# A down product in float16 halves instead of float32, in a transformer layer with experts

### What does this kernel compute?

```python
B, S, D, H, E = 16, 512, 128, 16, 64            # x is (16, 512, 128), float32
# attention on layernorm(x): causal, softmax, heads @ Wo, + its input, layernorm, gamma, beta
x = x + attention(layernorm(x))
# experts on layernorm(x): 32 experts of width 64, the 8 best of each token
logits = h @ gate_w.T
top_w, top_idx = top_k(softmax(logits), 8)       # top_w divided by its sum
comb = sum(one_hot(top_idx, 32) * top_w[..., None], axis=1)
for guw, dw, w_e in experts:
    g, u = split(h @ guw.T, 2)
    acc = acc + (u * silu(g) @ dw.T) * w_e[:, None]
x = x + acc
```

### What does the change do?

The weighed activations of a unit are split as every other operand is: ScalarE copies `a32` to a float16 `a_hi`, GpSimd subtracts it and writes `a_lo`, and three float16 matmuls stand for the float32 one. The two buffers of either half alternate. The ring slot of `a32` is free once `a_lo` is written. The down weights are split at the start as two more parts of 1024 columns, through the room of the score operands; `wd32` is gone. VectorE's second multiplication scales by 2^-8, and the last factor undoes that. `chosen` and `exm` lie in bank XB instead of SBUF. The lists of all engines are set anew: the loop's body begins at another point of the batch, and the order within it differs.

```diff
+UNIT_SHIFT = 2.0 ** -8
-PARTS = 9
+PARTS = 11
...
-        wd32 = sb("wd32", [P, EP, D], F32)
...
+        def down_part(k):
+
+            return QKV[:, 3072 + 8192 * k:4096 + 8192 * k]
...
+        SPLIT += [(WD, 1024 * k, 1024) for k in range(2)]
...
+        a_hi = sb("a_hi", [P, 2, S], F16)
+        a_lo = sb("a_lo", [P, 2, S], F16)
...
+        chosen, exm = (bank[XB][:, at:at + C * NE].rearrange("p (c e) -> p c e", c=C) for at in (P, 2 * P))
...
+                if m == 0 and q == 6:
+                    sp.wait_ge(w_lo_done, PARTS)
...
-                wait(sp, down_mm, p * EP + j - RING + 1)
+                wait(sp, a_lo_done, p * EP + j - RING + 1)
...
-                pe.wait_ge(a32_done, m * EP + j + 1)
-                mm(bank[XB][:, :], wd32[:, j, :], a32[:, j % RING, :], j == 0, j == EP - 1).then_inc(down_mm, 1)
+                if m == 0 and j == 0:
+                    pe.wait_ge(w_lo_done, PARTS)
+                pe.wait_ge(a_lo_done, m * EP + j + 1)
+                product(bank[XB][:, :], wh(WD, j * D, D), wl(WD, j * D, D), a_hi[:, j % 2, :], a_lo[:, j % 2, :],
+                        j == 0, j == EP - 1).then_inc(down_mm, 1)
...
+            def unit_high(p, j):
+                act.wait_ge(a32_done, p * EP + j + 1)
+                wait(act, down_mm, p * EP + j - 1)
+                copy(a_hi[:, j % 2, :], weighed(p, j)).then_inc(a_hi_done, 1)
...
-                dve.tensor_tensor(su[:, j % SU_SLOTS, :], bank[b][:, :], su[:, j % SU_SLOTS, :], ALU.mult).then_inc(su_done, 1)
+                dve.scalar_tensor_tensor(unit(p, j), bank[b][:, :], UNIT_SHIFT, unit(p, j),
+                                         ALU.mult, ALU.mult).then_inc(su_done, 1)
...
+            def unit_low(p, j):
+                pool.wait_ge(a_hi_done, p * EP + j + 1)
+                pool.tensor_tensor(a_lo[:, j % 2, :], weighed(p, j), a_hi[:, j % 2, :], ALU.subtract).then_inc(a_lo_done, 1)
...
-                second_inverse(n - 1); p_low(n, 3); p_low(n, 4); p_low(n, 5); weigh_unit(n - 1, 0); p_low(n, 6)
-                weigh_unit(n - 1, 1); p_low(n, 7); weigh_unit(n - 1, 2); split_maxima(n + 1, 0); weigh_unit(n - 1, 3)
...
+                p_low(n, 5); input_inverse(n + 2); p_low(n, 6); weigh_unit(n - 1, 0); keep_h(n + 1); weigh_unit(n - 1, 1)
+                unit_low(n - 1, 0); p_low(n, 7); weigh_unit(n - 1, 2); unit_low(n - 1, 1); weigh_unit(n - 1, 3); p_low(n, 8)
...
```

More of the change, by code:

```diff
@@ L46, in prob_col, with layer @@
     return {0: c * P, 1: 512 + (c - 1) * P, 2: 1024 + (c - 2) * P, 3: 896}[t]
-def layer(nc, x, wq, wk, wv, wo, gamma, beta, gate, gate_up, down, ident_c, mask_c, future_c, units_c, out):
+def layer(nc, x, wq, wk, wv, wo, gamma, beta, gate, gate_up, down, ident_c, mask_c,
+          future_c,
+          units_c, out):
     with ExitStack() as ctx:
@@ L64, in layer @@
         KA, KB, QA, QB = (score_ops[:, n] for n in range(4))
-        WCOLS = [D * 8, D * 8, D * 8, D * 8, EP * 2 * P, NE]
-        WQ, WK, WV, WO, WGU, WG = range(6)
+        WCOLS = [D * 8, D * 8, D * 8, D * 8, EP * 2 * P, NE, EP * D]
+        WQ, WK, WV, WO, WGU, WG, WD = range(7)
         NW = len(WCOLS)
@@ L119, in layer @@
         combT, yT = late[0:NE, :], late[:, :].rearrange("p (c d) -> p c d", c=C)
-        logits, dropped, chosen, shifted, ex, exm, comb = (
-            sb(name, [P, C, NE], F32) for name in ("logits", "dropped", "chosen", "shifted", "ex", "exm", "comb"))
+        logits, dropped, shifted, ex, comb = (
+            sb(name, [P, C, NE], F32) for name in ("logits", "dropped", "shifted", "ex", "comb"))
         top8 = sb("top8", [P, C, TOPK], F32)
@@ L146, in layer @@
         REST_SCALED = len(REST) + 7
+        REST_SCALED += 1
         W_LANDED = [16] * 6
+        W_LANDED += [32]
         def columns(w):
@@ L160, in score_bank, with unit, weighed @@
             return (S0, S1)[(h + u) % 2]
+        def unit(p, j):
+            return su[:, j % SU_SLOTS, :]
+        def weighed(p, j):
+            return a32[:, j % RING, :]
         def by_chunk(k):
             return bank[k][:, :].rearrange("p (c d) -> p c d", c=C)
+        chosen, exm = (bank[XB][:, at:at + C * NE].rearrange("p (c e) -> p c e", c=C) for at in (P, 2 * P))
         def half(k):
@@ L202, in layer @@
         a32_done, down_mm = sem("a32_done"), sem("down_mm")
+        a_hi_done, a_lo_done = sem("a_hi_done"), sem("a_lo_done")
         yT_done, yT_turned = sem("yT_done"), sem("yT_turned")
@@ L215, in wait, with spread_sem @@
                 eng.wait_ge(s, value)
+        def spread_sem(p, j):
+            return comb_spread[j % RING]
         block = ctx.enter_context(nc.Block())
@@ L231, in _ @@
             sp.dma_start(unsplit(WG), gate).then_inc(w_loaded[WG], 16)
-            sp.dma_start(wd32[:, :, :].rearrange("p a d -> p (a d)"), down).then_inc(wd_loaded, 16)
+            for k in range(2):
+                sp.dma_start(down_part(k), down[:, 1024 * k:1024 * k + 1024]).then_inc(w_loaded[WD], 16)
             def load_x(m):
@@ L285, in _ @@
[L285 to L289, removed]
@@ new lines, in _ @@
+            max_scores(2, 7, 0, R0, R1); down_product(0, 14); scores(2, 2, 1); scores(2, 2, 2); max_scores(2, 7, 1, R0, R1)
+            for n in range(2, B - 2):
+                down_product(n - 2, 15); times_v(n, 0, V); turn_out(n - 2); scores(n, 3, 0); max_scores(n, 7, 2, R0, R1)
+                scores(n, 3, 1); times_v(n, 1, V); values(n, 4, R0); values(n, 5, R1); turn_maxima(n, 3, V); scores(n, 3, 2)
+                scores(n, 4, 0); scores(n, 4, 1); turn_heads(n, 0, V); values(n, 6, R0); values(n, 7, R1); scores(n, 4, 2)
+                times_v(n, 2, V); turn_h2(n - 1); times_v(n, 3, V); scores(n, 5, 0); logit_product(n - 1); turn_heads(n, 1, V)
+                scores(n, 5, 1); gate_product(n - 1, 0, G); scores(n, 5, 2); scores(n, 6, 0); times_wo(n, 0, V)
+                scores(n, 6, 1); scores(n, 6, 2); turn_h(n + 1, V); up_product(n - 1, 0, U); scores(n, 7, 0)
+                turn_weights(n - 1); project(n + 1, 0, R0); project(n + 1, 1, R1); scores(n, 7, 1); times_v(n, 4, V)
+                max_scores(n + 1, 0, 0, R0, R1); gate_product(n - 1, 1, G); scores(n, 7, 2); up_product(n - 1, 1, U)
+                max_scores(n + 1, 0, 1, R0, R1); times_v(n, 5, V); scores(n, 8, 0); gate_product(n - 1, 2, G)
+                max_scores(n + 1, 0, 2, R0, R1); scores(n, 8, 1); up_product(n - 1, 2, U); project(n + 1, 2, R0)
+                project(n + 1, 3, R1); gate_product(n - 1, 3, G); turn_heads(n, 2, V); up_product(n - 1, 3, U)
+                max_scores(n + 1, 1, 0, R0, R1); down_product(n - 1, 0); gate_product(n - 1, 4, G); scores(n, 8, 2)
+                max_scores(n + 1, 1, 1, R0, R1); scores(n, 9, 0); scores(n, 9, 1); times_v(n, 6, V)
+                max_scores(n + 1, 1, 2, R0, R1); scores(n, 9, 2); gate_product(n - 1, 5, G); project(n + 1, 4, R0)
+                up_product(n - 1, 4, U); project(n + 1, 5, R1); down_product(n - 1, 1); times_v(n, 7, V); scores(n, 10, 0)
+                max_scores(n + 1, 2, 0, R0, R1); gate_product(n - 1, 6, G); up_product(n - 1, 5, U); scores(n, 10, 1)
+                turn_maxima(n + 1, 0, V); max_scores(n + 1, 2, 1, R0, R1); down_product(n - 1, 2); turn_heads(n, 3, V)
+                scores(n, 10, 2); gate_product(n - 1, 7, G); max_scores(n + 1, 2, 2, R0, R1); up_product(n - 1, 6, U)
+                scores(n, 11, 0); project(n + 1, 6, R0); project(n + 1, 7, R1); times_wo(n, 1, V); scores(n, 11, 1)
+                max_scores(n + 1, 3, 0, R0, R1); down_product(n - 1, 3); down_product(n - 1, 4); scores(n, 11, 2)
+                times_v(n, 8, V); max_scores(n + 1, 3, 1, R0, R1); gate_product(n - 1, 8, G); times_v(n, 9, V)
+                scores(n, 12, 0); up_product(n - 1, 7, U); max_scores(n + 1, 3, 2, R0, R1); gate_product(n - 1, 9, G)
+                turn_heads(n, 4, V); project(n + 1, 8, R0); up_product(n - 1, 8, U); project(n + 1, 9, R1)
+                down_product(n - 1, 5); times_v(n, 10, V); gate_product(n - 1, 10, G); scores(n, 12, 1)
+                max_scores(n + 1, 4, 0, R0, R1); scores(n, 12, 2); up_product(n - 1, 9, U); down_product(n - 1, 6)
+                scores(n, 13, 0); max_scores(n + 1, 4, 1, R0, R1); turn_maxima(n + 1, 1, V); gate_product(n - 1, 11, G)
+                scores(n, 13, 1); up_product(n - 1, 10, U); max_scores(n + 1, 4, 2, R0, R1); times_v(n, 11, V)
+                values(n + 1, 0, R0); scores(n, 13, 2); scores(n, 14, 0); project(n + 1, 10, R1); gate_product(n - 1, 12, G)
+                project(n + 1, 11, R0); up_product(n - 1, 11, U); down_product(n - 1, 7); turn_heads(n, 5, V)
+                max_scores(n + 1, 5, 0, R1, R0); scores(n, 14, 1); down_product(n - 1, 8); scores(n, 14, 2)
+                down_product(n - 1, 9); scores(n, 15, 0); max_scores(n + 1, 5, 1, R1, R0); times_wo(n, 2, V)
+                values(n + 1, 1, R1); scores(n, 15, 1); gate_product(n - 1, 13, G); times_v(n, 12, V)
```

(60 more changed lines are left out.)

1009 lines of the change are left out of this document (478 added, 531 removed).

### What does the profiler show before the change?

How to read it: one execution, slowest core, us unless ns; L and a number is a source line. 1 busy time by engine, 2 the same in 40 slices (tenths; PEclk the granted TensorE clock), 3 DMA queues, 4 the chain that set the end, 5 groups by cost and what they waited for, 6 DMA issues and landing times.

```text
span 1854.3 us, 49123 instructions
## 1 busy us (share of the span) xinstructions
PE 1773.4 (96%) x17734; PEld 1030.9 (56%) x17734; DVE 1460.7 (79%) x4459; ACT 1318.2 (71%) x2138; POOL 1139.8 (61%) x937
## 2 busy tenths in 40 slices
PE   4899999999999999999999999999999999999978
PEld 1465565555655555555555655555555555555643
DVE  7888878788787877878787787877878778887645
ACT  3788687686867868677686867768677686866742
POOL 2466575765757666575765657566575765656764
PEclk7999999999999999999999999999999999999999
DMA  7353525334263442525334262442526334262313
GB/s 210 72 109 76 137 72 131 95 85 118 59 167 76 111 118 63 143 65 150 93 89 114 62 169 70 115 121 62 140 63 155 88 86 118 54 168 56 85 56 98
DMA packets 180660, 190.94 MB, mean 103 GB/s; under 512 B 22466, under 2 KB 146242, under 8 KB 180162
## 3 DMA queue, kind: packets, MB, share of 16 engines
q1 hardware_dynamic: 180420, 187.80, 40.4%
HBM read 81.28 MB, written 5.24 MB: 47 GB/s over the span
## 4 chain that ended last, share of the span: by engine, by line
PE 79%; ACT 6%; DVE 5%; issue 4%; POOL 2%; DMA 2%; SPq 1%; POOLq 0%; ACTq 0%; DVEq 0%
PE bank_r L322 16%; PE bank_s L322 15%; PE bank_v L322 14%; PE bank_x L322 13%; PE bank_u L322 8%; PE bank_g L322 8%; PE bank_v L331 3%; ACT p L759 3%; POOL p_lo L1346 1%; DMA expert_room<-comb_rows 1%; ACT p_hi L700 1%; ACT bank_x L713 1%; PE bank_v L391 1%; POOL expert_room L1361 1%; DVE expert_room L1097 1%
## 5 line engine op out<-in xcount | busy, mean ns | idle before, releaser
L1346 POOL TENSOR_TENSOR p_lo<-p,p_hi 128x1280 f16<-128x1280 f32 x256 | 670.5, 2620 | 324.9 <-ACT p_hi L700 323.7
L759 ACT ACTIVATE p<-bank_s,back 128x512 f32<-128x512 f32 (+1 forms) x768 | 459.5, 612 | 134.3 <-PE bank_s L322 83.7
L996 DVE CUSTOM_DVE_ANT_0 max_junk<-bank_r,mask 128x384 f16<-128x384 f32 (+2 forms) x965 | 427.3, 484 | 91.3 <-PE bank_r L322 86.7
L1361 POOL TENSOR_TENSOR expert_room<-expert_room 128x512 f32<-128x512 f32 x256 | 324.1, 1273 | 214.1 <-DMA expert_room<-comb_rows 110.3
L322 PE MATMUL bank_s<-score_ops 128*128 128x512 f16 (+3 forms) x2048 | 412.2, 300 | 10.2 <-ACT p L759 7.5
L700 ACT ACTIVATE p_hi<-p 128x1280 f16<-128x1280 f32 x256 | 324.8, 1269 | 16.4 <-PE bank_v L322 14.6
L322 PE MATMUL bank_x<-expert_room,wd 128*128 128x512 f32 x512 | 273.4, 618 | 2.6 <-POOL expert_room L1361 2.5
L794 ACT ACTIVATE th<-bank_g,back 128x512 f32<-128x512 f32 x240 | 164.7, 686 | 143.3 <-PE bank_g L322 133.9
L322 PE MATMUL bank_v<-v_hi,p_hi 128*128 128x65 f16 x2510 | 254.1, 194 | 7.4 <-DVE oT L1014 5.7
L322 PE MATMUL bank_v<-v_lo,p_hi 128*128 128x64 f16 x2510 | 253.8, 193 | 0.0
L322 PE MATMUL bank_v<-v_hi,p_lo 128*128 128x65 f16 x2510 | 253.6, 194 | 0.0
(11 more groups left out here) (198 smaller groups left out, 3060.4 us busy)
## 6 DMA issues: line engine op xcount, KB each, us to landing
score_ops<-nat SPq DMA_DIRECT2D x768, 128.0 KB, 2.5
expert_room<-comb_rows SPq DMA_DIRECT2D x512, 128.0 KB, 3.0
xt<-in_x SPq DMA_DIRECT2D x16, 256.0 KB, 3.3
xb<-in_x SPq DMA_DIRECT2D x16, 256.0 KB, 3.1
out_y<-expert_room SPq DMA_DIRECT2D x16, 256.0 KB, 2.3
expert_room<-in_gate_up SPq DMA_DIRECT2D x1, 2048.0 KB, 10.7
score_ops<-rowmaxT SPq DMA_DIRECT2D x128, 4.0 KB
wd<-in_down SPq DMA_DIRECT2D x1, 1024.0 KB, 12.4
```

What stands on the lines that cost most here:

```text
L759: act.activation(p32[:, h % P_SLOTS, at:at + cols], bank[score_bank(h, u)][:, 0:cols], ACT.Exp, scale=back[:, SC_SCORE:SC_SCORE + 1]).then ...
L996: done = dve.tensor_tensor_reduce(max_junk[:, k % 2, at:at + cols], bank[b][:, at:at + cols], mask[:, S - cols:S], 1.0, NEG, ALU.add, ALU. ...
L1346: pool.tensor_tensor(p_lo[:, slot, :], p32[:, slot, :], p_hi[:, slot, :], ALU.subtract).then_inc(p_lo_done, 1)
L1361: pool.tensor_tensor(a32[:, j % RING, :], a32[:, j % RING, :], su[:, j % SU_SLOTS, :], ALU.mult).then_inc(a32_done, 1)
```

### What were the times without the change?

| | |
|---|---|
| time, median of 3 runs | 1853.59 us (1853.46 to 1853.94) |
| the profiled execution: time, span | 1856.08 us, 1854.3 us |
| TensorE busy | 1773.4 us (96%) |
| VectorE busy | 1460.7 us (79%) |
| ScalarE busy | 1318.2 us (71%) |
| GpSimd busy | 1139.8 us (61%) |
| chain that ended last | TensorE 79%, ScalarE 6%, VectorE 5%, issue 4% |
| first 100 us | TensorE busy 66.0 us, VectorE 82.5 us |

### What was predicted before the run?

The prediction took TensorE to bound the kernel. From 1853.6 us it took 50 for the down product and added 5 for new waits, 5 at the end and 4 at the start: 1817 us, range 1804 to 1838.

### What happened to the run time?

New time over old: 0.9839, so faster.

| | before | after |
|---|---|---|
| time, median of 4 runs | 1853.76 us (1853.46 to 1854.3) | 1824.12 us (1821.09 to 1826.76) |
| the profiled execution's span | 1854.3 us | 1822.3 us |
| ratio after / before | | 0.9839, interval 0.9822 to 0.9856 |

A forecast was written before the change was run, and what follows sets the result against it.

The forecast's parts named there:

- TensorE paces the middle: Inside the loop TensorE bounds the kernel, busy 109.4 of each 111 us; the other engines have room for the new work.
- The allowance of 5 us of new waits: In the loop, four engines above 80% in fixed order leave less slack: 5 us of new TensorE waits added.
- 0.21 us a unit: Down product on TensorE: 0.86 us as float32, 0.65 as three float16 matmuls; over 240 units 50 us less.
- About 5 us lost at the end: Last stretch: GpSimd sets the pace and a unit's chain is longer by a copy and a subtraction, about 5 us more.
- the full gain: For 240 units, where attention fills TensorE, 0.21 us less each, 50 us; only the last batch's 16 are judged apart.
- GpSimd sets the pace there: Last stretch: GpSimd needs 1.27 + 1.05 = 2.32 us a unit, where TensorE's gate, up and down products took 2.16.
- About 4 us at the start: At the start, two more weight parts reduced, halved and subtracted on a busy VectorE cost about 4 us.
- The rival, that the copies would hold up the exponentials: Copies among exponentials make TensorE wait for score banks: 70 us against 55 saved, some 1875 us; chance of slower 0.09.
- The marks and their product in a bank: Marks and their product moved into a bank keep the same sizes and matter little; no term in the sum.

The follow-up runs named there:

- run 11: Not a follow-up run: the words say that TensorE had already done 11 of the last batch's 32 gate and up products ahead.

### Why was the prediction right, with its middle and its ends both undersized?

The prediction was 1817 us, in a range of 1804 to 1838; the kernel took 1824.12 us (1853.76 before). The gain is clear of the noise, as the chance of 0.87 for faster said, but at 1.6% it is below a line of 2%, by which it would count as the same, with a chance of 0.04. Times within a run are told below by marks: the mark of a batch is VectorE's sum that ends its attention half. The 13 batches between the marks of batches 1 and 14 are the middle.

**The main cause.** A float32 matmul of 512 columns became three float16 ones, in loop batches where TensorE paces the kernel. Between two kernels in the new order that differ in this alone, both reading constants, without copies and subtractions, the swap was worth 61.4 us (1871.45 against 1810.09 us), 53.2 of them in the 13 batches of the middle: a batch fell from 110.9 to 106.8 us. In the profiled executions, the middle gained 55.0 us (1447.0 to 1392.0) and the two ends gave 23.0 of them back, which leaves 32.0; the medians differ by 29.6 us.

**The close total is in part luck.** Spread over the stretches, an estimate, the prediction's terms put about 39 us less on the middle, 1 us more on the start and 2 us more on the end. Measured were 55.0 us less, 6.7 more and 16.3 more. The middle was better by 16 us and the ends were worse by 20, and the two misses nearly cancel.

**TensorE paces the middle: right.** It was busy 109.4 of 111 us before and 98% of the time still after. ScalarE and GpSimd, which got the new work, rose to 83% and 82% of a batch, and that was free there: with the copies and subtractions left out a batch still took 106.8 us, and the 13 batches were only 2.3 us shorter. The allowance of 5 us of new waits was about twice that. A copy took 0.625 us, where 0.55 was put, and a subtraction 1.16 us, where 1.05 was put.

**0.21 us a unit: mis-sized.** It was read off one pair of starts, 0.86 us against 0.65. That product was one of the 14 in 84 that took 0.86 or 0.87 us to the next start; the others took 0.91 to 1.01, and the mean was 0.93 us, against 0.66 us for the three float16 matmuls after the change: 0.28 us a unit. The clean pair of kernels gives 0.256 us a unit, 4.1 us a batch, since in the new order a float32 product takes only 0.91 us in the mean.

Its size went with what stood beside it, but for 2 of the 84. In the trace before, it took 0.86 us behind a float16 matmul of 512 columns (or the float32 one of `o`), 0.91 behind a bfloat16 one of 128 columns, 0.94 behind a float16 one of 65 columns and 0.96 behind one of the `nat` matmuls (64*128 in the view). Directly before a `nat` matmul it took another 0.10 us. The three float16 matmuls after the change took 0.65 us behind 512 columns, 0.65 to 0.68 behind the bfloat16 one and 0.66 behind `nat`; between one of 65 columns and a `nat` matmul they took 0.74, where a float32 product took 1.03. So a matmul of `nat` next costs both forms about the same, and a short or `nat` matmul ahead costs the float32 form nearly alone. The loading of the weights, less well hidden behind a short matmul, fits this, though not the 0.96 us behind `nat` matmuls, whose starts lie 0.2 to 0.3 us ahead. By the groups of the kernel before (mean ns of one behind the comma), a float32 load takes twice as long as a float16 one of the same 128x128:

```profile
L322 PEld LDWEIGHTS bank_s<-score_ops 128*128 128x128 f16 x2048 | 156.1, 98 | 153.4 <-issue 43.6 <-ACT p L759 40.9
...
L322 PEld LDWEIGHTS bank_x<-expert_room,wd 128*128 128x128 f32 x512 | 82.2, 190 | 34.3 <-issue 11.2 <-POOL expert_room L1361 7.7
```

How much of the 0.05 to 0.15 us over the 0.86 it explains was not tried by itself, so this cause stays argued. The Trainium skill, "TensorE: Matmul & The Clock Gate", section "Weight-path perf modes", says that the fast weight load is on for 128 weights when the type is not FP32; the trace agrees, with 98 against 190 ns. The Trainium skill, "FP8 and Floating Point Precision", section "TensorE Precision Notes", says that a true FP32 product makes four passes through the array; the trace agrees, since 0.86 us, the shortest that any of them took, is four times the 0.215 us at which float16 matmuls of 512 columns follow each other.

**About 5 us lost at the end: the step that failed most.** It was 16.3 us: 84.1 to 91.9 us from the mark of batch 14 to that of batch 15, and 54.9 to 63.3 us behind it.

In the last stretch, the prediction put TensorE's 2.16 us a unit as the pace before and GpSimd's 2.32 as the pace after. The pace after was right: GpSimd took 2.35 us a unit, without a gap, 37.5 us for the 16 units. The pace before was not: they took 28.6 us, 1.8 us a unit. TensorE had run 11 of the 32 gate and up products ahead, while GpSimd waited for the experts' weights; the 21 left and the 16 float32 products come to 21 x 0.65 + 16 x 0.86 = 27.4 us, an estimate close to the 28.6. That wait is not new: it was 16.2 us before and 14.8 after. The 16 units take 8.9 us longer, start 1.3 us sooner behind the mark and are followed by 0.8 us more, which makes the 8.4 us of this stretch.

In the stretch ahead of it, the prediction counted batch 14's 16 units at the full gain. But this stretch is no batch of the loop: no projections of a next batch are left to fill TensorE. It grew by 7.8 us, and without copies and subtractions it was still 88.7 us long. So they cost 3.2 us there. With a float32 product on constants it was 90.9 us: the new order, with its early release of the ring, costs 6.8 us there, and the three float16 matmuls give 2.2 back. A part of this is that the new order puts about one head more of attention behind the mark of batch 14: in that kernel TensorE had 44 matmuls and 3.2 us more of busy time in this stretch than before, and 43 matmuls fewer in the middle. This much is work that only moved, and the middle's gain holds as much of it. What is left over was not separated.

**GpSimd sets the pace there: half of the truth.** The trace shows GpSimd without a gap in the last batch. Yet with its subtractions alone left out the kernel took 1817.69 us, and with ScalarE's copies out as well 1810.09; of the 14.0 us the subtractions are 6.4 and the copies 7.6. By the marks of the profiled executions the last two stretches took 155.2 us, 149.0 without the subtractions and 142.9 without both. With GpSimd relieved the copies still cost their half: by ScalarE's list, which holds them among the tanh; by the longer chain of a unit; or by their two buffers, for which ScalarE waited 9.6 us there for products two units back. The runs don't tell these apart.

**About 4 us at the start: 6.7 us.** The mark of batch 0 comes 5.2 us later, and batch 1's another 1.6. In a kernel without copies and subtractions, and with a float32 product straight from the weighed units, the mark of batch 0 came at the same 160.5 us, so the halves of the units don't cause it. The batch behind it took 113.0 us before, 112.4 without the copies and subtractions, and 114.5 with them, so there they cost about 2 us. The two further weight parts add two reductions of 1.2 us and two subtractions of 1.3 us to VectorE, an estimate of 5.0 us from their rows; leaving them out was not tried.

**The rival, that the copies would hold up the exponentials:** it did not come about in the middle. TensorE's waits for ScalarE's exponentials, which free the score banks, were 5.7 us before and 1.9 us after, between 200 and 1600 us of either trace. **That the new order of the lists made the gain** is refuted: the float32 product in the new lists, with its ring slots held until the product, took 1894.15 us, more than the 1853.76 of before. With an early release, and the product on constants, the 13 batches took 1442.9 us against 1447.0 before, so the order and the release bring 4 us of the 55, a part of them moved work. The marks and their product in a bank, which the prediction put at nothing, were not tried by themselves.

### What carries over to other kernels?

Price an instruction that is used at many places by the mean of its distances to the next start, not by one of them: here the one was 0.86 us and the mean 0.93, which makes the gain 0.28 us a unit where 0.21 was put. Read the pace of a stretch from the distance between its units, and not from the sum of an engine's instructions for one: the last batch's units came every 1.8 us, and not every 2.16, as a part of TensorE's work had been run ahead. Moving work off the busiest engine was free only in the stretches where that engine stayed the busiest; go through the first and the last stages one by one, for there the helpers' load and the longer chain came back, here 12 of 55 us. An edit that makes a buffer be read later also holds its ring slot longer, so a test that puts an old reader back has to keep the release, or it measures the ring.

### What did the runs show that was not expected?

- The ring of 4 slots: releasing a slot at the end of the product instead of at the end of the subtraction, with the float32 product, made a batch 116 to 118 us and the kernel 1959.95 us; with no copies in between it made 112 us a batch, against 110.9 with early release and the product on constants.
- VectorE's subtraction is no help where it has to wait in order: 16 subtractions a batch moved there from GpSimd made the last two batches 41 us longer (196 against 155), with 38.1 us of waits for the copies.
- The granted clock follows: over the stretch from the mark of batch 14 to that of batch 15 it was 1.00 of full speed before, 0.96 after and 0.88 with VectorE's subtractions, a mean of its two levels, 2.4 and 1.2 GHz, where TensorE was busy 77.5 of 84.0, 80.6 of 91.9 and 90.3 of 121.0 us. A part of what the waits at the end cost may thus be slower matmuls after them. After the change, a mean of 0.96 over 91.9 us is some 7 us at the lower level, which cost at most half of that, an estimate; how large the part was, was not separated.
- The time after the change varies by 5.7 us over 4 runs, where the kernel before varied by 0.8 us over as many, and by 3.2 us over 18 with the later ones (1853.31 to 1856.52). The fastest of the 4, 1821.09 us, had the highest mean granted clock, 0.991, and the slowest, 1826.76 us, the lowest, 0.986. What makes the clock differ was not looked for.
